# Pairwise products and a small network: fours transposed further ahead, sums visited unit by unit, dense rows stored later

**Profile.** The page is one execution under the profiler, slowest core; times in us unless marked ns, Lnnn a source line. Parts: engine busy times, 40 slices in busy tenths (PEclk is TensorE's granted clock), DMA queues, the critical chain, the costliest instruction groups (busy, mean ns, idle before and its releaser), DMA issues.

```text
span 843.3 us, 20752 instructions
## 1 busy us (share of the span) xinstructions
PE 740.7 (88%) x7600; PEld 491.1 (58%) x7600; DVE 654.5 (78%) x605; ACT 502.0 (60%) x3281; POOL 492.8 (58%) x518
## 2 busy tenths in 40 slices
PE   0378999899988999999969999899699999979998
PEld 0345665566645665566545666566456655556885
DVE  3667997889868997799767988898689978977321
ACT  4446674758446856667455847585566747665542
POOL 7777777777777777774777547775777350000000
PEclk9969999999989999999989999999999999999999
DMA  7722123212222222222131222222222121160100
GB/s 230 224 65 52 31 69 84 53 38 55 65 54 52 66 53 65 52 66 43 41 72 34 58 52 54 53 66 47 66 53 65 39 61 27 26 238 14 51 0 1
DMA packets 50333, 53.42 MB, mean 63 GB/s; under 512 B 16436, under 2 KB 37428, under 8 KB 50232
## 3 DMA queue, kind: packets, MB, share of 16 engines
q1 hardware_dynamic: 33848, 35.29, 15.2%
q0 software_dynamic: 16384, 16.81, 9.3%
HBM read 31.07 MB, written 4.33 MB: 42 GB/s over the span
## 4 chain that ended last, share of the span: by engine, by line
PE 64%; DVE 13%; issue 11%; POOL 4%; SPq 4%; DMA 3%; ACT 1%; DVEq 0%; ACTq 0%
PE t_ps L505 27%; PE z_ps L519 20%; DVE product L734 11%; PE t_ps L495 4%; PE x_ps L475 3%; SPq L376 2%; DVE x_lo L700 2%; POOL nat L452 2%; POOL landing L452 2%; PE t_ps L554 2%; PE t_ps L556 2%; PE t_ps L555 2%; PE z_ps L529 1%; DMA z_scratch<-z_stage 1%; DMA xe<-xt 1%
## 5 line engine op out<-in xcount | busy, mean ns | idle before, releaser
L734 DVE TENSOR_TENSOR product<-t_ps,xt 128x1024 f32<-128x1024 f32 x368 | 434.8, 1218 | 91.6 <-PE t_ps L505 87.7
L452 POOL DMA_INDIRECT landing<-tbl,ids_sb x384 | 366.8, 955 | 157.0 <-issue 114.9
L616 ACT ACTIVATE product<-product 128x64 f32<-128x64 f32 x1536 | 368.2, 244 | 24.3 <-DVE product L734 23.0
L505 PE MATMUL t_ps<-x_hi,k_hi 64*128 64x256 f32 x1600 | 257.7, 316 | 63.8 <-DVE x_lo L700 36.2
L616 ACT ACTIVATION_READ_ACCUMULATOR product<-product 128x1 f32 x1536 | 291.9, 190 | 0.0
L505 PEld LDWEIGHTS t_ps<-x_hi,k_hi 64*128 64x128 f32 x1600 | 156.9, 190 | 185.4 <-DVE product L734 124.4
L505 PE MATMUL t_ps<-x_hi,k_lo 64*128 64x256 f32 x1600 | 231.1, 282 | 0.0
L505 PE MATMUL t_ps<-x_lo,k_hi 64*128 64x256 f32 x1600 | 230.7, 282 | 0.0
L519 PE MATMUL z_ps<-product,selector 128*32 128x512 f32 x1600 | 210.5, 644 | 0.3 <-DVE product L734 0.3
L599 ACT ACTIVATE xt<-x_ps 128x512 f32<-128x512 f32 x64 | 38.4, 599 | 238.6 <-PE x_ps L475 238.6
L505 PEld LDWEIGHTS t_ps<-x_hi,k_lo 64*128 64x128 f32 x1600 | 157.8, 191 | 1.5
(11 more groups left out here) (45 smaller groups left out, 410.7 us busy)
## 6 DMA issues: line engine op xcount, KB each, us to landing
xe<-xt SPq DMA_DIRECT2D x128, 64.0 KB
xe<-xt SPq DMA_DIRECT2D x64, 128.0 KB
k_raw<-kern SPq DMA_DIRECT2D x15, 512.0 KB, 4.4
landing<-tbl,ids_sb POOLq DMA_INDIRECT x384
z_scratch<-z_stage SPq DMA_DIRECT2D x16, 256.0 KB
z_raw<-z_scratch SPq DMA_DIRECT2D x4, 1024.0 KB, 10.4
nat<-tbl,ids_sb POOLq DMA_INDIRECT x128, 2.4
z_scratch<-dense_t SPq DMA_DIRECT2D x64, 2.0 KB
```

The source lines that it names most:

```text
L452: pool.indirect_dma_start(out=to[:, t, a, :], out_offset=None, in_=tables[f][:, :], in_offset=bass.IndirectOffsetOnAxis(ap=ids_sb[:, c * T ...
L505: last = pe.matmul(t_ps[:, g % T_SLOTS, group, half, :], k[n // K_STEPS][rows, n % K_STEPS, :], x[rows, (c * FOURS + two // 2) % X_SLOTS, ...
L616: last = act.activation(place, place, ACT.Copy, accum_out=z_nat[:, t, block % 2, row:row + 1])
L734: dve.tensor_tensor(out, t, x, op=ALU.mult).then_inc(products_done, 1)
```

**Timings so far.**

| | before |
|---|---|
| median of 3 runs | 841.78 us (836.3 to 842.73) |
| the profiled execution, time | 845.08 us |
| the profiled execution, span | 843.3 us |
| granted clock of TensorE, mean | 0.962 |
| busy: TensorE matmul | 740.7 us (88%) |
| busy: TensorE weight load | 491.1 us (58%) |
| busy: VectorE | 654.5 us (78%) |
| busy: ScalarE | 502.0 us (60%) |
| busy: GpSimd | 492.8 us (58%) |

**Reference program.**

```python
e = jnp.stack([tbl_0[ids[:, 0]], ..., tbl_31[ids[:, 31]]], axis=1)   # 2048 x 32 x 64
row, col = np.triu_indices(32, k=1)
p = e[:, row]
q = e[:, col]
z = jnp.einsum('bni,oni,bno->bn', p, L0_rec_kernel, q)               # 2048 x 496
h = jnp.concatenate([z, dense_ctx], axis=1)
h = jnp.maximum(h @ W_top1 + b_top1, 0.0)
h = jnp.maximum(h @ W_top2 + b_top2, 0.0)
y = h @ W_top3
```

**Change tried.** Three things change. The sums of a unit are visited one unit at a time (25 visits a chunk, 13 before). The fours are transposed behind other items, and at an item that has both they come ahead of the sums. The 16 dense rows of two chunks are stored by a function of their own, which SyncE calls behind the filling of xe for p = 2 in the next chunk (at the end of the loop for the last two chunks); SyncE no longer waits for each block's store to finish.

```diff
--- before.py
+++ after.py
@@ -148,11 +148,11 @@
 
 
 
-BATCHES = [range(u, min(u + 2, UNITS)) for u in range(0, UNITS, 2)]
-
-
-FOUR_AT = (-11, -7, -4, 2, 10, 18, 26, 34)
-FIRST_FOUR_AT = (-1, -1, 2, 5, 13, 18, 28, 40)
+BATCHES = [range(u, u + 1) for u in range(UNITS)]
+
+
+FOUR_AT = (-10, -7, -4, 0, 6, 12, 22, 32)
+FIRST_FOUR_AT = (-1, -1, 2, 5, 13, 16, 27, 38)
 
 
 K_FIRST = 5
@@ -369,12 +369,12 @@
                 sp.wait_ge(z_copied, n + 1)
                 sp.dma_start(z_dram[w, 2 * b:2 * b + 2, :, part * CHUNK:(part + 1) * CHUNK].rearrange("s p n -> p s n"),
                              z_stage[:]).then_inc(z_stored, 16)
-                sp.wait_ge(z_stored, (n + 1) * 16)
-                if part:
-                    for n, (rows, row) in enumerate(DENSE_ROWS):
-                        if rows // 2 == b:
-                            sp.dma_start(z_dram[w, rows, row:row + 1, :], dense_t[n:n + 1, w * WIDE:(w + 1) * WIDE])\
-                              .then_inc(dense_stored, 16)
+
+            def store_dense(w):
+                sp.wait_ge(z_stored, 2 * (w + 1) * BLOCKS * 16)
+                for n, (rows, row) in enumerate(DENSE_ROWS):
+                    sp.dma_start(z_dram[w, rows, row:row + 1, :], dense_t[n:n + 1, w * WIDE:(w + 1) * WIDE])\
+                      .then_inc(dense_stored, 16)
 
             def fill_xe(c, p):
                 a, b = 4 * p, 4 * p + 2
@@ -408,6 +408,8 @@
             for c in range(CHUNKS):
                 for p in range(1, FOURS // 2):
                     fill_xe(c, p)
+                    if p == 2 and c and c % 2 == 0:
+                        store_dense(c // 2 - 1)
                 for b in range(BLOCKS):
                     if b and c + 1 < CHUNKS:
                         fill_xe(c + 1, 0)
@@ -418,6 +420,7 @@
                         sp.dma_start(w2_raw[:], w2.rearrange("(k p) n -> p k n", p=P)).then_inc(w_loaded, 16)
                         for w in range(WIDES - 1):
                             load_z(w)
+            store_dense(WIDES - 1)
             load_z(WIDES - 1)
             sp.wait_ge(y_made, 1)
             sp.dma_start(out.rearrange("(c n) o -> c (n o)", c=WIDES), y_sb[0:97:32, :]).then_inc(y_stored, 16)
@@ -534,10 +537,10 @@
                 transpose_four(c, q)
             for g in range(TOTAL):
                 contract(g)
+                for c, q in fours_at(g):
+                    transpose_four(c, q)
                 for u in units_at(g):
                     sum_unit(u)
-                for c, q in fours_at(g):
-                    transpose_four(c, q)
             for u in range(max(u for g in range(TOTAL) for u in units_at(g)) + 1, CHUNKS * UNITS):
                 sum_unit(u)
 
```

**Estimate beforehand.** TensorE and VectorE were taken to share the limit, the rest of a 90 us chunk being waits for each other. Terms: 13 (stores) + 10 (fours) + 20 (bursts) - 20 (visits) = 23 us off 841.8, about 819 us, range 800 to 838.

**Effect.** Faster: a run takes 7.7% less time than it did.

The kernel after takes 775.39 us (median of 4, 774.42 to 778.69) beside 841.54 us before: a ratio of 0.9232, 95% interval 0.9185 to 0.9279. That is 66 us less. The forecast was 819 us, range 800 to 838. The profiled execution of the kernel before took 845.08 us, so the two profiles are 69.6 us apart. Ratios are of the executions within 1.5% of a kernel's shortest; that leaves out executions of one kernel only, the one with the stores alone moved.

What follows compares the result with a forecast made beforehand.

Steps and rivals of the forecast that it cites:

- TensorE's demand after the change: TensorE's work per chunk: rises by 3 to about 82 us with the added visits, still under the 90 us chunk.
- VectorE's demand: VectorE's work per chunk of about 90 us: 81 us, from 62 products at 1.22 us and 8 splits at 0.68.
- the single visits: TensorE's sums: 96 added visits at about 0.25 us cost 24 us of its time, 20 on the path.
- shorter bursts: TensorE's bursts become 2.5 us, about two VectorE products; 20 of VectorE's 79.9 us waiting for contractions saved.
- The stores: SyncE's queue: 16 dense stores no longer hold up the xe copies; 13 us saved, all on the path.
- The fours: TensorE's x_lo waits: fours 3 and 4 split earlier serve their items at once; 10 of 26.5 us saved.
- strongest case for a slower kernel: TensorE alone sets the pace, visits count fully, fours save nothing, weight waits add 29 us: about 882 us; slower: 0.06.

**Why the prediction was wrong.**

**The cause of the outcome.** TensorE fills three slots of t_ps with contractions and VectorE empties them with its products, and each could do a chunk in less than the 90.9 us that it took. Waits kept interrupting them, and the change took most of these waits away: in seven chunks VectorE's time without work fell from 99.7 to 34.4 us and TensorE's from 54.7 to 8.1, and the seven chunks from 636.3 to 567.2 us. Done alone on the kernel before, the dense stores moved give 22 to 30 us (ratio 0.9638 for the executions with the higher clock, 817.7 us by the median of all), the sums visited unit by unit 23 us (0.9721), the fours transposed earlier 19 us (0.9777). All three together give 66 us (0.9232, interval 0.9185 to 0.9279). There is no single main cause, and the three nearly add up (64 to 72).

**What bounds it.** The prediction put TensorE's demand after the change at about 82 us a chunk. That is close: a chunk takes 81.0 us, TensorE is busy for 79.9 of them, and in pieces of the chain it works without a gap. Where the 79 us behind that 82 come from the prediction does not say; its rows have TensorE busy 176.4 of 190 us, 84 us a chunk, with half clock in it. It put VectorE's demand at 81 us, by 1.22 us a product and 0.68 a split. That is too much, since products behind each other overlap: two take 2.35 us and three 3.48. Its own row (161.4 of 190 us) gives 77 us a chunk, and after the change it is 76.1. From 90 us down to the demand of 82 there were 8 us a chunk to be had, some 60 us, and the prediction took only 23.

**The step that failed: the single visits, 20 us gained and 20 us paid.** A visit is TensorE's turn to the sums; a unit is two items' sums, eight matmuls. The prediction counted 96 more visits at 0.25 us as 24 us of TensorE's time, let 20 of them stand on the path, and gave 20 us back for shorter bursts: nothing in all. Measured, the single visits are worth 23 us on the kernel before and 21 to 22 us on the kernel with the other two parts done (797.2 to 775.4 us). The two rows on the burst were read rightly (a pair of units takes 1.85 us, a single one 1.00), but the cost did not come on top: in seven chunks TensorE was busy 564.5 us with pairs and 559.1 with single units. With pairs and no late operand the two engines ran in a loop of 6.19 us: a contraction, a pair of units and a contraction on TensorE (3.76 us), and behind them two products of VectorE (2.35 us), of which the second freed the slot that the loop's next round needed. With single units the same five items and two units took 5.93 us, TensorE working throughout. Over seven chunks VectorE's time without work fell from 56.3 to 34.4 us, and those 22 us are the gain. On the kernel before, the single visits also lowered the waits for x_lo and the time at half clock, so there the 23 us are not from bursts alone.

**The stores: 13 us counted, 22 to 30 us measured.** The prediction was that the dense rows, stored just ahead of the copies that fill xe (fields rearranged, which some products read), make VectorE wait, and that moving them wins those waits. Place and mechanism were right. SyncE's queue gave 10.94 us to 16 dense stores just ahead of the copies of xe, and the three waits of 13.9 us in all are gone. What the term left out is what such a wait does to TensorE, which ran dry for 4.6 us and then found its clock at the lower of its two levels (1.2 instead of 2.4 GHz). This line shows it in the kernel before, just behind the stall at 425 us (the column behind the five busy times is the granted clock):

```profile
431.00:434.00 3.00, 3.00 (x18) 1.18 (x20) 3.00 (x3) 0.00 (x0) 2.39 (x3) 0.50 0.15 30
```

From 100 to 700 us the profiled execution of the kernel before stood at the half clock for 40.9 us, with the stores moved 27.2 (in the longest of its executions), with the visits or the fours alone 17.0 and 20.5, and after the whole change 3.4 (summed from windows of 5 us as twice one minus the granted clock). What the half clock costs was measured where the late xe was kept and TensorE was given idle work in those three waits: half-clock time fell by 17 us and the kernel from 821.4 to 816.0 us, so about a third of it, within the width of the intervals. By that third, the 37.5 us that the change took away are worth 12 us, and were TensorE the limit all that time, 19 us: an estimate of 12 to 19 of the 69.6 us between the two profiled executions. It is less for a middle execution of the kernel before, as the profiled one had a mean clock of 0.962 and the middle one 0.973. The Trainium skill, in "TensorE: Matmul & The Clock Gate", section "Part 1: The HAM clock gate (the 'warmup' mystery)", says that the clock is gated by how busy TensorE has been and that the half rate is the state of an idle array. The traces agree: 0.50 behind an idle wait, and 1.00 where the middle one of the three waits was filled. By the same page of the Trainium skill, section "HAM oscillation — how this bites in real kernels", the extra time is half of the throttled time, which would be an estimate of 8.5 us for those 17. Here 5.4 were measured; whether VectorE held the pace for part of that time, or the difference is noise, is not shown.

**The fours: 10 us counted, 19 us measured.** Four fields transposed earlier give an earlier x_lo, the remainder that VectorE makes and TensorE's contractions need. That the waits for x_lo would go was right: 24.7 us from 100 to 700 us, none with the fours moved. The term took less than half of them, with the reason that some fours have time, though VectorE stops behind such a wait too: its waits for contractions fell from 74.3 to 56.6 us with the fours alone moved. The half clock fell with this part as well, from 40.9 to 20.5 us. The order of sums and fours inside an item, which is in the change as well, does nothing that can be measured: with the sums first again the kernel after takes 775.9 us instead of 775.4.

**The way to the other side.** The prediction's strongest case for a slower kernel was that TensorE alone sets the pace, so that all visits count (882 us). It did not come about, since the visits are a gain.

What stays open: how the gain of the stores divides between the clock and the time to fill the slots again, and whether moving the stores or dropping SyncE's wait for each block's store counts in it. Only the visits were taken out of the full change; the stores and the fours were tried alone on the kernel before, but not left out of the kernel after.

**What to carry to other kernels.**

Where two engines pass a few slots to and fro and both are busy most of the time (here 91% and 84% of seven chunks), work out each one's demand for a period by itself, from its busy time and not from the time of one instruction. The larger demand is what the period can fall to: here TensorE's was about 80 us, and the period went from 90.9 to 81.0. Count a small added cost on an engine against that demand, not against the time. Look for the small things that put a third party into the loop: sixteen tiny stores on a queue ahead of an urgent copy, an operand made two items too late, two long pieces of work in a row.

**What the runs showed of the hardware.**

- A wait of TensorE of 4.6 us was followed by granted clocks of 0.64, 0.50 and 0.72 in the three windows of 3 us from 428 to 437 us of the kernel before, in sum about 7 us at half clock. Transposes that nobody reads, placed in three such waits, kept the clock at 1.00 in two of them and left 0.76 behind the third; the kernel took 816.0 us instead of 821.4.
- A unit of eight matmuls on one visit takes 1.00 us and two units 1.85 us, so 12 more visits a chunk would be 1.8 us. TensorE's busy time in seven chunks did not show it: 564.5 us with pairs, 559.1 with single units.
- Products of VectorE behind each other overlap: one takes 1.22 us, two 2.35, three 3.48.
- A store of one dense row of 2 KB holds SyncE's queue for 0.6 to 0.7 us, as does a copy of 64 KB into xe (0.6), so 16 of them take 10 to 11 us.
